# A two-layer graph network on one core: who writes the edges' one-hot columns, VectorE or ScalarE

## The chip, the cores and the metric

The kernel runs on one core of one Trainium2 chip. The metric is the device time of one execution in microseconds (us), the median of the runs shown. The engines are TensorE (PE, with its weight loads as PEld), VectorE (DVE), ScalarE (ACT), GpSimd (POOL) and SyncE (SP).

## The reference

There are 6250 nodes with 128 features, 200000 edges sorted by destination, and a 128-wide attribute for each edge. Cut to what matters:

```python
h = jnp.maximum(_layernorm(x), 0.0)
msg = relu(concat([h[src], edge_attr]) @ W_msg + b_msg)
summed = segment_sum(msg, dst)                       # the edges' messages, added per node
mean_msg = summed / maximum(counts, 1)
x = x + relu(_layernorm(concat([h, mean_msg]) @ W_upd + b_upd) * gamma + beta + h)
# second layer: two normalized graph convolutions (128 -> 16 -> 128) over the same edges
h = jnp.maximum(_layernorm(x), 0.0)
x = x + gcn(relu(gcn(h, W1, b1)), W2, b2)
```

## The kernel before, in words

**Tiling.** Edges are taken in 49 iterations (`NT`), one for each tile of 128 nodes. An iteration has 32 edge tiles of 128 edges (`TILES`), in 8 groups of 4 (`NG`, `GT`); the last has 7 groups. Every engine has a program of its own, in order, and `over_iterations` writes it out iteration by iteration (`k`) and, within it, slot by slot (`n`, one slot a group).

**A group's way.** GpSimd gathers the source nodes' rows by four indirect DMAs from a table of `h @ W_msg_top` (line 567), into one of 8 buffers; it waits for `joined`, so that it runs at most one iteration (8 groups) ahead of TensorE. TensorE multiplies the edges' attributes (`multiply_edges`, L1378) and adds the gathered rows (`join`, L1386). ScalarE turns the bank into messages (`messages`, L1214). TensorE then adds the messages to their nodes in `scatter` (L1408): each tile's 128 messages are multiplied by a 128x48 matrix `hot`, which has a one in row e at the column of edge e's destination, counted from the first destination of a pair of groups. This column number is `dst_loc`, set by `find_columns` (m = 0) on VectorE one iteration ahead. Before, VectorE writes `hot` in `edge_hots` (L798), one compare of 128x192 elements for a group of four tiles, in the middle of the slot before the one in which the group is joined. Iteration 0's groups are prepared in `begin()`, on VectorE too. `hot` has 4 buffers (`HB`).

**Beside it**, the same iterations count an adjacency matrix for the second layer: VectorE writes two windows' one-hot matrices a slot (`one_hots`: L805, L808, three each a window), TensorE multiplies them (`half`, L1395), and ScalarE copies a pair of windows out of PSUM and checks it (`copy_pair`: L1228 and L1232, each with a read of its accumulator). The node tile that is finished is updated in small steps spread over the slots: VectorE and ScalarE hand it to each other and to TensorE (`update`, `degree`; ScalarE's are L1239, L1245, L1254, L1257, L1260, L1263; TensorE's degree count is L1427).

**Order on ScalarE in slot n**: `messages(n)`, `copy_pair` of the pair before, `update`, `degree`. **On TensorE**: `multiply_edges(n+1)`, `half` twice, `scatter(n-1)`, `degree`, `update`, `join(n+1)`. **On VectorE**: small steps, first window, small steps, `edge_hots(n+1)`, small steps, second window, small steps. After the last iteration, TensorE, VectorE and ScalarE finish the second layer from the stored counts; GpSimd has no part in that.

Of the kernel before, what the change touches and what calls it, by code (L numbers as in the profile page):

```python
# [11 lines left out]
ACT = mybir.ActivationFunctionType  # L12
# [4 lines left out]
GT = 4  # L17
SG = 2
SPAN = 48
# [5 lines left out]
def gnn_kernel(nc, x, pairs, samples, src_l, dst_l, firsts, edges_T, W_msg, b_msg, W_upd, b_upd, gamma, beta, W1, b1, W2,  # L25
# [7 lines left out]
    NG = TILES // GT  # L33
# [7 lines left out]
    HB = 4  # L41
# [23 lines left out]
    with ctx:  # L65
# [3 lines left out]
        def sem(name):  # L69
            return ctx.enter_context(nc.semaphore(name))  # L70
# [31 lines left out]
        iota = sb("iota", [P, P])  # L102
        base_i = sb("base_i", [P, NT], I32)
        node_base, lag_base = sb("node_base", [P, NT]), sb("lag_base", [P, NT])
        ones = sb("ones", [P, 1])
# [18 lines left out]
        dst_loc = sb("dst_loc", [P, 2, TILES])  # L124
# [18 lines left out]
        hot = sb("hot", [P, HB, GT, SPAN])  # L143
# [48 lines left out]
        def at_least(eng, s, v):  # L192

            if not isinstance(v, int) or v > 0:
                eng.wait_ge(s, v)
# [68 lines left out]
        COLUMNS = 12  # L264
        DEG_DVE, U_DVE, U_ACT, U_PE = 4, 12, 5, 3
        SLOTS = 4

        def over_iterations(eng, emit):

            for k in range(NT):  # L270
                emit(k, k % 2, k // 2)
# [4 lines left out]
        def groups_of(k):  # L276

            if isinstance(k, int) and k >= NT:
                return [0] * NG
            return LAST_GROUPS + [0] * (NG - LG) if is_last(k) else [GT] * NG  # L280
# [5 lines left out]
        def pairs_before(k, n):  # L286

            if n == 0:
                return [(k - 1, PAIRS - 1)] if k else []
            return [(k, p) for p in pairs_at(k, n - 1)]  # L290

        def after(k, q, i, n):

            if n + 1 < NG:
                return (k, q, i, n + 1) if groups_of(k)[n + 1] else None
            return None if is_last(k) else (k + 1, 1 - q, i + q, 0)
# [106 lines left out]
        with nc.Block() as block:  # L403
# [171 lines left out]
            def _(dve):  # L575
# [160 lines left out]
                def find_columns(k, q, i, m):  # L736

                    d, inside = key_tmp[:, 0, :, :], key_tmp[:, 1, :, :]
                    tile = cell_of[:, q, :, :].bitcast(I32)
                    loc = dst_loc[:, q, :]  # L740
                    if m == 0:
                        dve.wait_ge(dst_in[q], i * 16 + 16)
                        ins = dve.tensor_tensor(loc.rearrange("p (s t) -> p s t", s=NS),
                                                dst_rows[:, q, :].rearrange("p (s t) -> p s t", s=NS),
                                                wide(firsts_f[:, bass.ds(k, 1), :].rearrange("p a s -> p (a s)"),
                                                     SG * GT), ALU.subtract)
                    elif m not in (4, 6):
                        dve.wait_ge(columns, k * COLUMNS + m)
                    if m == 1:
                        ins = dve.tensor_scalar(inside_span[:, :], loc, 0.0, None, ALU.is_ge)  # L750
                    if m == 2:
                        ins = dve.scalar_tensor_tensor(inside_span[:, :], loc, float(SPAN), inside_span[:, :],
                                                       ALU.is_lt, ALU.mult)
                    if m == 3:

                        ins = dve.scalar_tensor_tensor(inside_span[:, :], dst_rows[:, q, :], lag_base[:, bass.ds(k, 1)],
                                                       inside_span[:, :], ALU.is_ge, ALU.mult)
                    if m == 4:
                        dve.wait_ge(keys_in[q], i * 16 * WINDOWS + 16 * WINDOWS)
                        ins = dve.tensor_scalar(d, keys[:, q, :, :, 0], window_base_of(k), None, ALU.subtract)  # L760
                    if m == 5:
                        ins = dve.tensor_tensor(d, d, window_base[:, :, :], ALU.subtract)
                    if m == 6:

                        ins = dve.tensor_scalar(tile, keys[:, q, :, :, 1], 7, None, ALU.logical_shift_right)
                    if m == 7:
                        ins = dve.tensor_scalar(inside, d, 1.0, None, ALU.is_ge)
                    if m == 8:
                        ins = dve.scalar_tensor_tensor(inside, d, float(SUB + 1), inside, ALU.is_lt, ALU.mult)
                    if m == 9:  # L770
                        ins = dve.scalar_tensor_tensor(d, tile, float(SUB), d, ALU.mult, ALU.add)
                    if m == 10:
                        ins = dve.scalar_tensor_tensor(key_low[:, q, :, :], tile, float(-P), keys[:, q, :, :, 1], ALU.mult,
                                                       ALU.add)
                    if m == 11:
                        ins = dve.tensor_tensor(cell_of[:, q, :, :], d, inside, ALU.mult)
                    ins.then_inc(columns, 1)
# [16 lines left out]
                def edge_hots(k, q, i, n):  # L794

                    c = groups_of(k)[n]
                    at_least(dve, scattered, k * NG + (n + 1 - HB))
                    dve.tensor_tensor(hot[:, n % HB, 0:c, :], over(iota[:, 0:SPAN], c),  # L798
                                      wide(dst_loc[:, q, n * GT:n * GT + c], SPAN), ALU.is_equal).then_inc(hot_ready, 1)
# [181 lines left out]
                def emit(k, q, i):  # L981
                    dve.wait_ge(columns, k * COLUMNS + COLUMNS)
                    dve.sem_inc(stood, 1)
                    for n in range(NG):
                        between(k, q, i, n, 0)
                        windows = [2 * p + u for p in pairs_at(k, n) for u in range(2)]
                        for w in windows[0::2] if len(windows) < 4 else windows[0:2]:
                            one_hots(k, q, w)
                        between(k, q, i, n, 1)
                        ahead = after(k, q, i, n)  # L990
                        if ahead and ahead[0]:
                            edge_hots(*ahead)
                        between(k, q, i, n, 2)
                        for w in windows[1::2] if len(windows) < 4 else windows[2:4]:
                            one_hots(k, q, w)
                        between(k, q, i, n, 3)
# [151 lines left out]
            def _(act):  # L1148
# [62 lines left out]
                def messages(k, n, c):  # L1211
                    act.wait_ge(joined, k * NG + (n + 1))
                    at_least(act, scattered, k * NG + (n + 1 - HB))
                    act.activation(msgs[:, n % HB, 0:c, :], pm[n % 2][:, 0:c * D].rearrange("p (t f) -> p t f", f=D),  # L1214
                                   ACT.Relu).then_inc(msgs_ready, 1)

                def copy_pair(k, q, i, p):

                    act.wait_ge(half_done, k * WINDOWS + (2 * p + 2))
                    act.sem_inc(stood, 1)  # L1220
                    if p == 0 and not is_first(k, 2):

                        act.wait_ge(counted, k - 1)
                        act.sem_inc(stood, 1)
                        act.wait_ge(cells_stored[q], i * 16)
                        act.sem_inc(stood, 1)
                    pair = cell_banks[p % 2][:, :, 0:CELLS]
                    act.activation(cells[:, q, :, 2 * p:2 * p + 2, :].rearrange("p a w d -> p w a d"),  # L1228
                                   pair.rearrange("p w (a d) -> p w a d", d=SUB), ACT.Copy,
                                   accum_out=tally[:, q, 0, p:p + 1], saturate=False)  # L1230
                    at_least(act, pair_copied, k * PAIRS + p)
                    act.activation(over_junk[:, :, :], pair, ACT.Relu, bias=neg_exact[:, 0:1],  # L1232
                                   accum_out=tally[:, q, 1, p:p + 1]).then_inc(pair_copied, 1)
# [32 lines left out]
                def emit(k, q, i):  # L1266
                    for n, c in enumerate(groups_of(k)):
                        if c and k:
                            messages(k, n, c)
                        for b, p in pairs_before(k, n):  # L1270
                            copy_pair(b, b % 2, b // 2, p)
                        update(k, n)
                        degree(k, n)
# [16 lines left out]
                for t in range(2):  # L1290
                    last = act.activation(h2_late[:, t, :], x_sb[:, NT - 2 + t, :], ACT.Relu, bias=late[:, 12 + t:13 + t],
                                          scale=late[:, 10 + t:11 + t])
# [660 lines left out]
```

## Time and profile before

| what | us |
|---|---|
| median of 3 runs | 2188.43 (2182.57 to 2198.9) |
| the profiled execution, device time | 2182.96 |
| its span in the profile | 2180.4 |
| PE busy | 1857.0 |
| POOL busy | 1529.2 |
| DVE busy | 1482.6 |
| ACT busy | 1028.8 |

Busy time is the time in which an engine has an instruction under way; the time in which its sequencer prepares one is not in it. Times of single instructions are from the profiled execution, so they are set against its own time.

### The profile page before, as it was taken

How to read it: one execution, taken by the hardware profiler on the slowest of the kernel's cores; microseconds unless marked ns; L12 is line 12 of the kernel's file. 1: busy time of each engine (PE TensorE's matmuls, PEld its weight loads, DVE VectorE, ACT ScalarE, POOL GpSimd, SP SyncE). 2: the span in 40 equal slices, each digit the busy share in tenths (PEclk: the TensorE clock that was granted, in tenths of full speed). 3: DMA queues.
4: the chain of work that ended last, by engine and by line, in shares of the span. 5: the costliest groups of instructions: out<-in, count | busy, mean ns of one | idle time of the engine just before them, and what ended most of it. 6: DMA issues, size and time to landing. Idle time of an engine off the chain costs nothing.

```text
span 2180.4 us, 53847 instructions
## 1 busy us (share of the span) xinstructions
PE 1857.0 (85%) x16333; PEld 1421.5 (65%) x16333; DVE 1482.6 (68%) x7488; ACT 1028.8 (47%) x2348; POOL 1529.2 (70%) x1574
## 2 busy tenths in 40 slices
PE   5799888988888888888888888888888988888877
PEld 4577666666666666666666666666666666666666
DVE  7588667676666676676766767767766677767621
ACT  5366445455544454455545545545454445455300
POOL 7567777777777777777777777777777777777200
PEclk9999999999999999999999999999999999999998
DMA  7345444444444445445445445445446446445894
GB/s 197 89 122 155 120 135 131 119 135 135 119 136 139 119 137 145 117 136 150 119 136 154 118 132 164 118 136 164 117 137 168 118 136 173 119 137 157 309 364 173
DMA packets 282986, 320.86 MB, mean 147 GB/s; under 512 B 158059, under 2 KB 220693, under 8 KB 282694
## 3 DMA queue, kind: packets, MB, share of 16 engines
q1 hardware_dynamic: 224756, 211.14, 31.8%
q0 software_dynamic: 50016, 102.53, 18.0%
q10 hardware_dynamic: 7922, 3.71, 0.6%
q8 instruction: 133, 2.18, 0.4%
q14 instruction: 159, 1.30, 0.2%
HBM read 273.05 MB, written 44.15 MB: 145 GB/s over the span
## 4 chain that ended last, share of the span: by engine, by line
POOL 57%; issue 19%; PE 16%; DMA 3%; DVE 2%; ACT 1%; POOLq 0%; DVEq 0%; ACTq 0%
POOL work L567 57%; DMA work<-y_table,src_rows 3%; PE bank L1386 3%; PE bank L1378 2%; PE cell_banks L1395 2%; PE bank L1408 2%; PE cell_banks L1565 2%; PE bank L1565 1%; DVE cell_hot L805 1%; PE bank L1598 1%; DVE low_hot L808 1%; PE bank L1427 0%; PE bank L1501 0%; PE bank L1366 0%; PE bank L1365 0%
## 5 line engine op out<-in xcount | busy, mean ns | idle before, releaser
L567 POOL DMA_INDIRECT work<-y_table,src_rows x1531 | 1490.5, 974 | 493.6 <-issue 464.5
L805 DVE TENSOR_SCALAR cell_hot<-cell_key,cell_of 128x392 bf16<-128x392 f16 x2352 | 647.3, 329 | 9.2 <-PE cell_banks L1395 2.9
L1386 PE MATMUL bank<-work,wu_cat 128*128 128x512 f32 x766 | 450.3, 671 | 233.3 <-DMA work<-y_table,src_rows 232.3
L1228 ACT ACTIVATE cells<-cell_banks 128x784 fp8e4<-128x784 f32 x392 | 323.1, 824 | 568.1 <-PE cell_banks L1395 568.1
L1378 PEld LDWEIGHTS bank<-wm_bot,work 128*128 128x128 f32 x3126 | 445.0, 206 | 199.0 <-issue 198.9
L1395 PE MATMUL cell_banks<-cell_hot,low_hot 128*128 128x392 bf16 x2352 | 480.5, 342 | 10.8 <-DVE low_hot L808 10.6
L808 DVE TENSOR_SCALAR low_hot<-iota_b,key_low 128x128 bf16<-128x128 bf16 x2352 | 483.7, 277 | 0.0
L1378 PE MATMUL bank<-wm_bot,work 128*128 128x128 f32 x3126 | 446.9, 290 | 0.0
L1214 ACT ACTIVATE msgs<-bank 128x512 f32<-128x512 f32 x391 | 233.7, 598 | 419.3 <-PE bank L1386 396.8
L1408 PEld LDWEIGHTS bank<-hot,msgs 128*128 128x128 f32 x3126 | 403.4, 192 | 35.2 <-issue 7.2
L1408 PE MATMUL bank<-hot,msgs 128*128 128x48 f32 x3126 | 387.8, 267 | 5.4 <-DVE aggT L819 4.3
L1232 ACT ACTIVATE over_junk<-cell_banks,neg_exact 128x784 bf16<-128x784 f32 x392 | 355.6, 907 | 0.0
L1395 PEld LDWEIGHTS cell_banks<-cell_hot,low_hot 128*128 128x128 bf16 x2352 | 238.4, 102 | 143.0 <-issue 23.5
L1386 PEld LDWEIGHTS bank<-work,wu_cat 128*128 128x128 f32 x766 | 119.9, 197 | 269.4 <-DMA work<-y_table,src_rows 255.3
L906 DVE RECIPROCAL ut<-ut 128x1 f32<-128x1 f32 x47 | 7.7, 164 | 196.7 <-ACT ut L1260 191.8
L798 DVE TENSOR_TENSOR hot<-iota,dst_loc 128x192 f32<-128x192 f32 x391 | 133.1, 340 | 0.0
L819 DVE TENSOR_TENSOR aggT<-aggT,bank 128x48 f32 x196 | 39.6, 202 | 127.1 <-PE bank L1408 73.9
L845 DVE TENSOR_SCALAR ud<-bank 128x1 f32<-128x1 f32 x48 | 7.6, 158 | 114.5 <-PE bank L1450 111.4
L1232 ACT ACTIVATION_READ_ACCUMULATOR over_junk<-cell_banks,neg_exact 128x1 f32 x392 | 78.9, 201 | 0.0
L1228 ACT ACTIVATION_READ_ACCUMULATOR cells<-cell_banks 128x1 f32 x392 | 76.1, 194 | 0.0
L1427 PE MATMUL bank<-parts,cells 128*128 128x49 bf16 x2401 | 70.8, 185 | 0.0
L1427 PEld LDWEIGHTS bank<-parts,cells 128*128 128x128 fp8e4 x2401 | 70.7, 98 | 0.1
(246 smaller groups left out, 1190.2 us busy)
## 6 DMA issues: line engine op xcount, KB each, us to landing
work<-in_edges_T SPq DMA_DIRECT2D x195, 512.0 KB
adjacency<-cells SPq DMA_DIRECT2D x47, 784.0 KB
work<-y_table,src_rows POOLq DMA_INDIRECT x1531
keys<-in_pairs SPq DMA_DIRECT2D x784, 3.0 KB
work<-adjacency SPq DMA_DIRECT2D x15, 784.0 KB, 10.9
aggT<-adjacency SPq DMA_DIRECT2D x9, 784.0 KB, 9.5
spare<-adjacency SPq DMA_DIRECT2D x9, 784.0 KB, 9.7
hT<-adjacency SPq DMA_DIRECT2D x8, 784.0 KB, 9.3
```

The lines of the kernel that those rows point to most:

```text
L567: pool.indirect_dma_start(gathered[n][:, t, :], None, table[:, :], bass.IndirectOffsetOnAxis(ap=src_rows[:, q, n * GT + t:n * GT + t + 1], ...
L798: dve.tensor_tensor(hot[:, n % HB, 0:c, :], over(iota[:, 0:SPAN], c), wide(dst_loc[:, q, n * GT:n * GT + c], SPAN), ALU.is_equal).then_inc ...
L805: dve.tensor_scalar(cell_hot[:, w % HB, t, :], cell_key[:, :], cell_of[:, q, w, t:t + 1], None, ALU.is_equal)
L808: last = dve.tensor_scalar(low_hot[:, w % HB, t, :], iota_b[:, :], key_low[:, q, w, t:t + 1], None, ALU.is_equal)
L1214: act.activation(msgs[:, n % HB, 0:c, :], pm[n % 2][:, 0:c * D].rearrange("p (t f) -> p t f", f=D), ACT.Relu).then_inc(msgs_ready, 1)
L1228: act.activation(cells[:, q, :, 2 * p:2 * p + 2, :].rearrange("p a w d -> p w a d"), pair.rearrange("p w (a d) -> p w a d", d=SUB), ACT.Co ...
L1232: act.activation(over_junk[:, :, :], pair, ACT.Relu, bias=neg_exact[:, 0:1], accum_out=tally[:, q, 1, p:p + 1]).then_inc(pair_copied, 1)
L1378: last = pe.matmul(pm[n % 2][:, t * D:t * D + D], edge_in[:, at:at + P], wm_bot[:, :], start=t == 0, stop=False)
L1386: pe.matmul(pm[n % 2][:, 0:c * D], ident, gathered[n][:, 0:c, :].rearrange("p t f -> p (t f)"), start=False, stop=True).then_inc(joined, 1)
L1395: last = pe.matmul(cell_banks[p % 2][:, w % 2, 0:CELLS], low_hot[:, w % HB, t, :], cell_hot[:, w % HB, t, :], start=t == 0, stop=t == WK - 1)
L1408: last = pe.matmul(acc[:, 0:SPAN], msgs[:, b, t, :], hot[:, b, t, :], start=n % SG == 0 and t == 0, stop=ends and t == c - 1)
L1427: last = pe.matmul(upd[:, LOW:LOW + SPLIT + 1], in_tile[:, a, :], parts[0][:, a, :], start=a == 0, stop=a == NT - 1)
```

## The change

In `emit` of VectorE the call of `edge_hots` goes. ScalarE gets a function of that name and calls it in each slot behind `messages` and ahead of `copy_pair`. It writes the same matrix in another way, as max(0, 1 - |column - dst_loc|): four activations (Abs, one a tile, 128x48, since the bias is one number a partition) and one over the whole group (Relu with scale -1 and bias 1, 128x192, in place), which waits for the four by a semaphore of its own, `hot_apart`. The groups of iteration 0 stay on VectorE. The loop's other iterations, "from the second on", are all moved. `find_columns` gets a wait, so that `dst_loc` is not overwritten before ScalarE has read it.

```diff
@@ (VectorE) find_columns @@
                     if m == 0:
                         dve.wait_ge(dst_in[q], i * 16 + 16)
+                        if k >= 2:
+
+                            dve.wait_ge(hot_ready, (k - 1) * NG)
@@ (VectorE) emit @@
                         between(k, q, i, n, 1)
-                        ahead = after(k, q, i, n)
-                        if ahead and ahead[0]:
-                            edge_hots(*ahead)
                         between(k, q, i, n, 2)
@@ (ScalarE) @@
+                def edge_hots(k, q, i, n):
+
+                    c = groups_of(k)[n]
+                    at_least(act, scattered, k * NG + (n + 1 - HB))
+                    act.wait_ge(columns, k * COLUMNS + 1)
+                    for t in range(c):
+                        last = act.activation(hot[:, n % HB, t, :], iota[:, 0:SPAN], ACT.Abs,
+                                              bias=dst_loc[:, q, n * GT + t:n * GT + t + 1], scale=-1.0)
+                    last.then_inc(hot_apart, 1)
+                    act.wait_ge(hot_apart, k * NG + n + 1 - FIRST_HOTS)
+                    at_least(act, hot_ready, FIRST_HOTS)
+                    act.activation(hot[:, n % HB, 0:c, :], hot[:, n % HB, 0:c, :], ACT.Relu, bias=ones[:, 0:1],
+                                   scale=-1.0).then_inc(hot_ready, 1)
@@ (ScalarE) emit @@
                         if c and k:
                             messages(k, n, c)
+                        ahead = after(k, q, i, n)
+                        if ahead and ahead[0]:
+                            edge_hots(*ahead)
                         for b, p in pairs_before(k, n):
```

(`FIRST_HOTS` is `NG`, the 8 groups of iteration 0.)

## Rows read from the trace of the kernel before

**Rows 1.** The page, busy time of each engine over the span.
```profile
PE 1857.0 (85%) x16333; PEld 1421.5 (65%) x16333; DVE 1482.6 (68%) x7488; ACT 1028.8 (47%) x2348; POOL 1529.2 (70%) x1574
```

**Rows 2.** The waits: engine, line, waited for; us in total, times, longest.
```profile
ACT cells L1228 <- PE cell_banks L1395: 568.1, 389, 8.1
POOL work L567 <- issue: 474.1, 1533, 7.1
PEld bank L1386 <- DMA work<-y_table,src_rows: 255.3, 166, 5.7
POOL work L567 <- PE bank L1386: 7.9, 26, 0.3
```

**Rows 3.** The gathers' line, L567: duration ns min/median/max, first and last start.
```profile
L567 POOL DMA_INDIRECT work<-y_table,src_rows x1531: 941/947/1862, 69.0 to 2032.0; - x192
```

**Rows 4.** GpSimd in order of time near 110 us: start, us, [idle before].
```profile
109.04 0.95 POOL L567 DMA_INDIRECT work<-y_table,src_rows  x1 [0.30 <-issue]
117.11 1.04 POOL L567 DMA_INDIRECT work<-y_table,src_rows  x1 [7.12 <-issue]
```

**Rows 5.** Stretches: busy PE, PEld, DVE, ACT, POOL (x), PEclk, DMA share, GB/s.
```profile
100.00:200.00 100.00, 94.41 (x705) 68.02 (x705) 85.78 (x441) 62.77 (x141) 71.05 (x73) 0.97 0.43 123
1000.00:1100.00 100.00, 86.16 (x665) 65.65 (x664) 71.39 (x361) 52.50 (x120) 76.22 (x79) 0.98 0.54 147
```

**Rows 6.** The chain that ended last, in order of time, at three places.
```profile
185.36 1.27 PE bank L1427 x49
217.52 1.27 PE bank L1427 x49
...
2031.98 5.68 DMA work<-y_table,src_rows
...
2037.71 0.91 PE bank L1386 x2
```

**Rows 7.** ScalarE's groups by form: count | busy us, mean ns | idle before, releaser.
```profile
L1214 ACT ACTIVATE msgs<-bank 128x512 f32<-128x512 f32 x390 | 233.3, 598 | 419.3 <-PE bank L1386 396.8 <-PE bank L1366 20.2 <-issue 2.0
...
L1263 ACT ACTIVATE h_sb<-x_sb,ut 128x128 f32<-128x128 f32 x47 | 23.0, 488 | 1.1 <-DVE ut L909 1.1
...
L1257 ACT ACTIVATE ut<-uag,eps 128x1 f32<-128x1 f32 x47 | 13.7, 291 | 0.0
...
L1239 ACT ACTIVATE base_i<-ud 128x1 f32<-128x1 f32 x48 | 10.0, 208 | 0.0
...
L1181 ACT ACT_TABLE_LOAD x1 | 1.3, 1283 | 10.5 <-DVE moments L628 10.5
...
L1214 ACT ACTIVATE msgs<-bank 128x384 f32<-128x384 f32 x1 | 0.5, 491 | 0.0
```

**Rows 8.** ScalarE in order of time: four activations in a row, and one slot.
```profile
47.27 1.63 ACT L1189 ACTIVATE spare<-x_sb,shifts,scales 128x128 f32<-128x128 f32 x4
...
1007.23 0.60 ACT L1214 ACTIVATE msgs<-bank 128x512 f32<-128x512 f32 x1
1008.80 0.82 ACT L1228 ACTIVATE cells<-cell_banks 128x784 fp8e4<-128x784 f32 x1 [0.98 <-PE cell_banks L1395]
...
1010.41 0.20 ACT L1232 ACTIVATION_READ_ACCUMULATOR over_junk<-cell_banks,neg_exact 128x1 f32 x1
```

**Rows 9.** The moved compare's line, L798, on VectorE: duration ns min/median/max.
```profile
L798 DVE TENSOR_TENSOR hot<-iota,dst_loc x391: 296/345/396, 45.5 to 2035.6; 128x192 f32<-128x192 f32 x195, 128x144 f32<-128x144 f32 x1
```

**Rows 10.** Gathers that start under an L798: first, a long one, and last.
```profile
125.93 0.35 DVE L798 TENSOR_TENSOR hot<-iota,dst_loc 128x192 f32<-128x192 f32 x1
126.25 0.95 POOL L567 DMA_INDIRECT work<-y_table,src_rows  x1 [0.30 <-issue]
...
902.01 0.35 DVE L798 TENSOR_TENSOR hot<-iota,dst_loc 128x192 f32<-128x192 f32 x1
902.08 1.25 POOL L567 DMA_INDIRECT work<-y_table,src_rows  x1 [0.30 <-issue]
...
2022.64 0.35 DVE L798 TENSOR_TENSOR hot<-iota,dst_loc 128x192 f32<-128x192 f32 x1
2022.81 1.11 POOL L567 DMA_INDIRECT work<-y_table,src_rows  x1 [0.30 <-issue]
```

**Rows 11.** Gathers that start under VectorE's L805: the first and the last.
```profile
122.20 1.05 POOL L567 DMA_INDIRECT work<-y_table,src_rows  x1 [0.30 <-issue]
...
2028.09 1.08 POOL L567 DMA_INDIRECT work<-y_table,src_rows  x1 [0.30 <-issue]
```

More of the change, by code:

```diff
@@ L266, in gnn_kernel @@
         SLOTS = 4
+        hot_apart = sem("m_hot_distances")
+        FIRST_HOTS = NG
         def over_iterations(eng, emit):
```

## The prediction

> **What bounds the kernel now.** I read the busy times first, and they mislead: PE is busy 85% of the span, POOL 70%, DVE 68%, ACT 47% [rows 1]. The waits say more. POOL's only large entry is "issue", 474.1 us over 1533 instructions, 0.31 us each: the gap between a gather and the next while its sequencer prepares it. For TensorE the page puts just 7.9 us on POOL in 26 waits, none over 0.3 us, which is no more than the usual gap. TensorE in turn sits idle 255.3 us in 166 waits for gathered rows [rows 2]. So GpSimd never stops: a gather takes 947 ns in the middle, and there are 1531 of them in the loop [rows 3]. It stands still once, for 7.12 us ahead of 117.11 us, where it is one iteration ahead of TensorE [rows 4]. From there to the last gather at 2032.0 us lie 1531 - 32 = 1499 gathers, so 1498 pitches in 1914.9 us, 1.278 us each, or **40.9 us an iteration** of 32. The chain then goes from the last gather's landing to TensorE's join at 2037.71 us and on through the second layer, without GpSimd [rows 6].
>
> The others have room. Right after 117 us TensorE has eight groups to catch up; there it is busy 94.41 us in 100, and an iteration takes it 217.52 - 185.36 = 32.2 us [rows 5, 6]. That is its own pace. In the middle of the run it is at 86.16 us in 100, VectorE at 71.39, ScalarE at 52.50 and POOL at 76.22, which with the 0.30 us gaps is all of its time [rows 5]. The end therefore moves by two things alone: a change in the gathers' pitch, or an engine that needs over 40.9 us an iteration.
>
> **What VectorE loses.** The loop's compares go: 391 less the 8 of iteration 0 are 383, at 345 ns [rows 9], 132 us of work. VectorE waits elsewhere, so of itself that is worth 0.
>
> **What ScalarE gets.** 383 groups of five activations. No row is a 128x48 activation from SBUF with a pointer as bias. I build it: 128 columns more cost 598 - 491 = 107 ns, so 0.84 ns a column; one column with a pointer bias takes 291 ns [rows 7]. That gives 291 + 47 x 0.84 = 330 ns for the Abs and 291 + 191 x 0.84 = 451 ns for the Relu. Four in a row take 1.63 us where one takes 480 [rows 8] (the 488 ns row [rows 7] is of the same form), so each pair overlaps by about 0.10 us. Four Abs: 3 x 0.23 + 0.33 = 1.02 us; the Relu waits for the last one and adds 0.45 and some 0.05 for the semaphore. **1.5 us a group**, 12.0 us an iteration. The bounds: below, with no pointer at all, 208 ns for one column [rows 7] and the same slope, so four in 3 x 0.15 + 0.25 and a Relu of 0.37, 1.07 us without a wait; above, four at 488 ns without overlap and a Relu like the 598 ns one, 2.55 us.
>
> The Trainium skill (ScalarE: Activation LUTs, What ACT_TABLE_LOAD costs) gives 280 ns + 0.833 ns a column with a pointer bias and 93 ns of overlap. By that the group would cost 3 x 0.227 + 0.32 + 0.44 = 1.44 us, an estimate; the rows above agree with its parts.
>
> ScalarE now has 1028.8 us in 49 iterations, 21.0 each [rows 1], beginning and end included. With 12.0 it has 33.0 of 40.9 us (bounds 29.6 and 41.4). Where do the 1.5 us lie in a slot? `messages` ends at 1007.83 us and the copy waits for TensorE until 1008.80, 0.98 us later [rows 8]; over the run this idle time is 568.1 us in 389 waits, 1.46 us a slot [rows 2]. The five activations fall into just this hole. The copy behind them starts up to 0.5 us late, TensorE needs that pair's bank only two pairs on, and the `hot` is needed a slot later. In the catch-up after 117 us a slot of ScalarE becomes 0.60 + 1.5 + 1.81 (1008.80 to 1010.61) = 3.9 us, near TensorE's 4.0 (32.2 / 8): the catch-up gets somewhat slower, GpSimd's 5.1 us a group is still not reached. Worth 0. If that cover is gone (ScalarE above 40.9), each us more costs 47 us.
>
> **The waits added.** `find_columns` waits for `hot_ready` of groups that ScalarE finished in slot 6 of the iteration before the last one; VectorE at that point depends on TensorE's slot 0, which needs ScalarE's slot 7. It never binds: 0. The wait for `columns` is a whole iteration old: 0. `hot_apart` is in the 1.5 us. Behind ScalarE's five stand its copy and the steps that VectorE waits for; the delay of up to 0.5 us meets buffers of two pairs. No DMA is issued or moved.
>
> **What the gathers get.** This is the only term that counts. Of the 1497 gathers from 120 us on I noted what VectorE was running when each began. 127 begin under an L798 (the first and the last of them in [rows 10]), and last 1.025 us on average; the closer the compare's start lies to the gather's, the longer: 1.25 us where they are 0.07 us apart, as if the gather stood until the compare was done [rows 10]. The 499 that begin under an L805 take 0.992 us (the first and the last in [rows 11]); unhindered it is 947 ns [rows 3]. Without the compare some other work of VectorE stands at that place, or none. If always L805: 127 x 0.033 = 4 us gained; if always nothing: 127 x 0.078 = 10 us. I take **8 us**, nearer to the second, since VectorE also has more idle time. Upper bound: all 378 gathers that touch an L798 anywhere take 1.003 us; 378 x 0.056 = 21 us. Lower bound 0: the delay only changes its cause.
>
> The Trainium skill (SBUF — State Buffer, Who interferes with whom) says that a VectorE instruction with two SBUF inputs shuts out a GpSimd instruction that reads SBUF, while ScalarE waits for nobody. The L798 has two such inputs, and the gather reads its indices there; the long rows agree.
>
> **Sum.** 2180.4 - 8 = 2172.4 us of span; outside the span lie 2182.96 - 2180.4 = 2.6, so 2175.0. The median of the runs is 1.0025 times the profiled one: **2180 us**.
>
> **Rivals.**
> *A, nothing (20%).* The gathers take their 0.974 us (mean) under other VectorE work: 2188. For it: the 8 us are a difference of averages. Against: the 1.25 us row.
> *B, ScalarE becomes the bound (9%, slower).* At over (40.9 - 21.0) / 8 = 2.49 us a group. At the upper bound of 2.55 it needs 41.4 us an iteration, 0.5 x 47 = 24 us more: 2212; with the copy waiting again behind it, 1 us an iteration, 2260. Against: every row puts an activation of this size at 0.3 to 0.5 us with overlap.
> *C, table loads (2%, slower).* If Abs were not in the loaded table, each return to Sqrt would load twice; three places an iteration, 6 x 1.283 us [rows 7] = 7.7 us, so 33.0 + 7.7 = 40.7, on the edge of 40.9; with a wait at each load as long as the load itself 48.4, +7.5 x 47 = 353 us: 2540. The trace shows one load for Relu, Copy and Sqrt together [rows 7], and no Abs. The Trainium skill (ScalarE: Activation LUTs, Table sets: the hidden batching unit) states that abs is in every set; no row of before bears on it.
> *D, the handing over (6%, slower).* Steps that VectorE awaits from ScalarE come late by 1.5 us each, five an iteration in a row: 7.5 us on 32.2 gives 39.7, still under 40.9; only with 2 us more does it count, +0.8 x 47 = 38 us: 2226.
> *E, more than thought (5%).* All contention with the gathers goes with the compares, 21 us or more: 2165 or below.
>
> **How the numbers follow.** The forecast has 58%, A 20%. The range takes in A and E's edge and the begin of B and D: 2160 to 2206, which leaves out about 2 in 10. A difference of about 1% (22 us) is what can be told from none here. Faster by over 1%: E's half and noise, 0.05. Slower: B, C, D less what falls within 1%, and noise, 0.13. Same: 0.82.
>
> **What would show it.** Right: POOL's waits are still all "issue"; the gathers' mean falls from 0.974 to about 0.968; ACT busy rises by 500 to 560 us (383 x 1.47 us, less what overlaps); the idle time ahead of L1228 falls from 568 us to under 200; one table load; DVE busy falls by 130. Wrong: POOL waits for PE's L1386 by over 1 us, many times, or an L1228 with no idle time before it, or more than one table load. What would make the prediction wrong is an activation in this place that costs above 2.4 us a group.

## The result, and the profile after

The changed kernel takes 2168.79 us (median of 5 runs, 2165.18 to 2174.25) against 2188.43 us before (2182.57 to 2198.9): a ratio of 0.991, 95% interval 0.989 to 0.993. That is 19.6 us less, where the prediction had 8; the time lies inside its range of 2160 to 2206 us.

Its page, busy time of each engine, which answers to [rows 1]:

```profile
span 2172.4 us, 56191 instructions
...
PE 1875.9 (86%) x16333; PEld 1438.7 (66%) x16333; DVE 1413.1 (65%) x7105; ACT 1524.9 (70%) x4262; POOL 1505.5 (69%) x1574
```

ScalarE has 496 us more, VectorE 70 less, and POOL 24 less, though its 1574 instructions are the same. The costliest groups that matter (count | busy, mean ns | idle before, releaser):

```profile
L569 POOL DMA_INDIRECT work<-y_table,src_rows x1531 | 1466.7, 958 | 507.1 <-issue 478.1
...
L1225 ACT ACTIVATE hot<-iota,dst_loc 128x48 f32<-128x48 f32 x1531 | 383.5, 328 | 0.0
L1244 ACT ACTIVATE cells<-cell_banks 128x784 fp8e4<-128x784 f32 x392 | 320.2, 817 | 71.5 <-PE cell_banks L1414 69.0
...
L1230 ACT ACTIVATE hot<-hot,ones 128x192 f32<-128x192 f32 x383 | 174.2, 455 | 12.4
```

The gather (line 569 now) has a mean of 958 ns; the page of before gives 1490.5 us of busy time for it and 974 ns. The 16 ns times 1531 are the 24 us. The new activations take 328 and 455 ns. ScalarE's idle time ahead of the copy, 568.1 us before [rows 2], is 71.5.

One slot of ScalarE, in order of time (start us, us), which answers to [rows 8]:

```profile
1002.28 0.60 ACT L1216 ACTIVATE msgs<-bank 128x512 f32<-128x512 f32 x1 [1.33 <-PE bank L1405]
1002.77 1.00 ACT L1225 ACTIVATE hot<-iota,dst_loc 128x48 f32<-128x48 f32 x4
1003.80 0.45 ACT L1230 ACTIVATE hot<-hot,ones 128x192 f32<-128x192 f32 x1
1004.25 0.82 ACT L1244 ACTIVATE cells<-cell_banks 128x784 fp8e4<-128x784 f32 x1
```

From 1002.77 to 1004.25 us the five activations take 1.48 us, and they lie where ScalarE waited for TensorE before. The waits of the changed kernel (us in total, times, longest):

```profile
POOL work L569 <- issue: 487.7, 1537, 19.5
...
PEld bank L1405 <- DMA work<-y_table,src_rows: 231.1, 139, 6.0
...
POOL work L569 <- PE bank L1405: 6.7, 22, 0.3
```

GpSimd is still the bound: TensorE waits for gathered rows, and GpSimd waits for TensorE nowhere over 0.3 us, but for one standstill near the beginning, of 19.5 us here and 7.12 us before [rows 4]. That one hides half of the gain in this pair of profiles: the loop's gathers take 24 us less, GpSimd stands still 12.4 us more, and with 1.4 us more ahead of the first gather and 2.1 behind the start of the last the spans differ by only 8.0 us. What lies behind that is settled with the experiments.

### The profile page after: what moved, and what is told of

It reads as the page before. It is cut to its first block, busy times and chain, and to the rows that moved or that the text cites. A ratio compares the mean times of both kernels' runs of the same rounds, so it can differ in the third digit from the quotient of the medians.

```text
span 2172.4 us, 56191 instructions
## 1 busy us (share of the span) xinstructions
PE 1875.9 (86%) x16333; PEld 1438.7 (66%) x16333; DVE 1413.1 (65%) x7105; ACT 1524.9 (70%) x4262; POOL 1505.5 (69%) x1574
## 4 chain that ended last, share of the span: by engine, by line
POOL 57%; issue 19%; PE 15%; DMA 4%; DVE 3%; ACT 1%; POOLq 0%; DVEq 0%; ACTq 0%; SPq 0%
POOL work L569 57%; DMA work<-y_table,src_rows 4%; PE bank L1405 2%; PE bank L1397 2%; PE cell_banks L1414 2%; PE cell_banks L1584 2%; PE bank L1427 2%; PE bank L1584 1%; DVE cell_hot L810 1%; PE bank L1617 1%; DVE low_hot L813 1%; PE bank L1384 0%; PE bank L1446 0%; PE bank L1385 0%; PE bank L1520 0%
## 5 line engine op out<-in xcount | busy, mean ns | idle before, releaser
L569 POOL DMA_INDIRECT work<-y_table,src_rows x1531 | 1466.7, 958 | 507.1 <-issue 478.1
L810 DVE TENSOR_SCALAR cell_hot<-cell_key,cell_of 128x392 bf16<-128x392 f16 x2352 | 656.2, 333 | 20.3 <-PE cell_banks L1414 14.4
L1397 PEld LDWEIGHTS bank<-wm_bot,work 128*128 128x128 f32 x3126 | 450.3, 208 | 201.3 <-issue 201.3
L813 DVE TENSOR_SCALAR low_hot<-iota_b,key_low 128x128 bf16<-128x128 bf16 x2352 | 494.2, 279 | 0.0
L1397 PE MATMUL bank<-wm_bot,work 128*128 128x128 f32 x3126 | 452.0, 292 | 0.0
L1225 ACT ACTIVATE hot<-iota,dst_loc 128x48 f32<-128x48 f32 x1531 | 383.5, 328 | 0.0
L1244 ACT ACTIVATE cells<-cell_banks 128x784 fp8e4<-128x784 f32 x392 | 320.2, 817 | 71.5 <-PE cell_banks L1414 69.0
L1230 ACT ACTIVATE hot<-hot,ones 128x192 f32<-128x192 f32 x383 | 174.2, 455 | 12.4
```

The costliest lines, as they stand in the source:

```text
L569: pool.indirect_dma_start(gathered[n][:, t, :], None, table[:, :], bass.IndirectOffsetOnAxis(ap=src_rows[:, q, n * GT + t:n * GT + t + 1], ...
L810: dve.tensor_scalar(cell_hot[:, w % HB, t, :], cell_key[:, :], cell_of[:, q, w, t:t + 1], None, ALU.is_equal)
L813: last = dve.tensor_scalar(low_hot[:, w % HB, t, :], iota_b[:, :], key_low[:, q, w, t:t + 1], None, ALU.is_equal)
L1225: last = act.activation(hot[:, n % HB, t, :], iota[:, 0:SPAN], ACT.Abs, bias=dst_loc[:, q, n * GT + t:n * GT + t + 1], scale=-1.0)
L1230: act.activation(hot[:, n % HB, 0:c, :], hot[:, n % HB, 0:c, :], ACT.Relu, bias=ones[:, 0:1], scale=-1.0).then_inc(hot_ready, 1)
L1397: last = pe.matmul(pm[n % 2][:, t * D:t * D + D], edge_in[:, at:at + P], wm_bot[:, :], start=t == 0, stop=False)
```

## The experiments

**The beginning, and the changed kernel again.** No edit; the changed kernel and the kernel before were each run and profiled once more.

> The changed kernel once more, as the yardstick of this chip. All theories: ratio to the kernel before 0.989 to 0.993, gathers' mean 0.956 to 0.958 us, one standstill of GpSimd near the beginning. If the 19.5 us standstill of the first profile came from TensorE's lower clock in the first 100 us and not from the change, it is near 7 us here where the granted clock of the beginning is full.

> The kernel before once more, for a second profile of it. Theory P (the compare explains the gathers' gain): gathers' mean 0.970 to 0.972 us as in the run with both, the unhindered median 944 ns as in the later profiles; the first profile's 947 ns is then a difference between executions, worth 3 ns x 1531 = 5 us. Rival N: 0.974 us and 947 ns again, so that the change moves the unhindered gather too. On the beginning: GpSimd's one standstill is 12 to 16 us here as in the other later profiles, not 7.1; if it is 7 again, the change lengthens it.

The changed kernel gave 2170.23 us, ratio 0.9922 (0.9908 to 0.9935), gathers' mean 957 ns. The kernel before gave 2188.46 us, ratio 0.9994 (0.9975 to 1.0013). The gathers' line in its second profile (duration ns min/median/max), and then GpSimd's largest wait (us in total, times, longest):

```profile
L567 POOL DMA_INDIRECT work<-y_table,src_rows x1531: 940/944/1862, 71.0 to 2038.3; - x192
```

```profile
POOL work L567 <- issue: 481.8, 1536, 14.1
```

The mean is 972 ns, and the median 944, not the 947 of [rows 3]. So 2 to 3 ns of the first pair's 16 were a difference between executions of the same kernel. The standstill is 14.1 us in this one without the change, 16.2 in the changed kernel's second profile. It goes roughly with TensorE's clock. The stretch from 60 to 130 us of the changed kernel's first profile, and then of the first profile before (busy PE, PEld, DVE, ACT, POOL, then the granted clock, DMA share, GB/s):

```profile
60.00:130.00 70.00, 58.44 (x272) 40.94 (x272) 36.11 (x177) 21.55 (x49) 30.51 (x32) 0.73 0.26 67
```

```profile
60.00:130.00 70.00, 56.86 (x375) 37.58 (x374) 47.88 (x235) 28.71 (x60) 41.37 (x42) 0.93 0.33 88
```

At 0.73 of full clock (a mix of both levels, 1.2 and 2.4 GHz) TensorE gets through 272 matmuls in 70 us, at 0.93 through 375. GpSimd stands still until TensorE has joined the first group of iteration 1. That join, in the changed kernel and then in the one before:

```profile
128.21 1.02 PE L1405 MATMUL bank<-work,wu_cat 128*128 128x512 f32 x2
```

```profile
115.31 1.02 PE L1386 MATMUL bank<-work,wu_cat 128*128 128x512 f32 x2
```

The next gather begins 0.78 us behind its end in both, at 130.01 and 117.11 us. In the second profile of before the clock there is 0.83. What lowers it was not tried. No run shows that the change lengthens the beginning: without ScalarE's part the standstill is 7.1 to 16.2 us in five profiles (16.2 in the run without any compare, below), with it 7.6 to 19.5 in eight.

**The compare taken out, with nothing in its place.** VectorE's compare of the loop is left out and ScalarE gets nothing: the matrix keeps the values of iteration 0, so the results are not the reference's.

```diff
                     at_least(dve, scattered, k * NG + (n + 1 - HB))
+                    if k:
+                        dve.sem_inc(hot_ready, 1)
+                        return
                     dve.tensor_tensor(hot[:, n % HB, 0:c, :], over(iota[:, 0:SPAN], c),
```

> The kernel before, with VectorE's compare of the loop left out and nothing in its place (the matrix holds iteration 0's values, so the scatter's results are not the reference's). Theory P (the compare holds the gathers up): gathers' mean 0.956 us, ratio 0.989 to 0.992, as the changed kernel has it. Rival S (ScalarE's five activations cost something that the gain hides): this one is faster than the changed kernel by what they cost, over 5 us. Rival N (the lower mean is a difference between executions, not of the change): mean 0.970 us or above, ratio 0.998 to 1.002.

Measured: 2174.44 us, ratio 0.9933 (0.9912 to 0.9955), a little above the 0.989 to 0.992 that were expected, which the interval still touches. The gathers:

```profile
L567 POOL DMA_INDIRECT work<-y_table,src_rows x1531 | 1465.3, 957 | 505.8 <-issue 477.7
```

957 ns, as in the changed kernel. So all the gain comes from the compare that is no longer there, and ScalarE's 558 us of activations (383.5 + 174.2) cost nothing: their own run is not slower than this one.

**The compare added again.** The changed kernel, with VectorE's compare of 128x192 as well, at its old place, into `unused`, a part of a tile that the loop doesn't need.

```diff
                         between(k, q, i, n, 1)
+                        ahead = after(k, q, i, n)
+                        if ahead and ahead[0]:
+                            c, at = groups_of(ahead[0])[ahead[3]], ahead[3] * GT
+                            at_least(dve, unused_done, (ahead[0] - 1) * NG + ahead[3])
+                            dve.tensor_tensor(unused[:, 0:c, :], over(iota[:, 0:SPAN], c),
+                                              wide(dst_loc[:, ahead[1], at:at + c], SPAN), ALU.is_equal)\
+                               .then_inc(unused_done, 1)
                         between(k, q, i, n, 2)
```

> The changed kernel, and VectorE does the compare of 128x192 as well, at its old place, into room that nothing reads. Theory P: gathers' mean back at 0.974 us, ratio 0.998 to 1.002, since ScalarE's part costs nothing. Rival S: above 1.003, since it has both costs. Rival N: 0.991, no difference from the changed kernel.

Measured: 2185.39 us, ratio 0.9988 (0.9974 to 1.0002). The compare and the gathers on its page:

```profile
L571 POOL DMA_INDIRECT work<-y_table,src_rows x1531 | 1486.4, 971 | 501.5 <-issue 471.0
...
L1001 DVE TENSOR_TENSOR stats<-iota,dst_loc 128x192 f32<-128x192 f32 x383 | 130.5, 341 | 0.0
```

The mean is back at 971 ns and the time at that of before. Against the changed kernel's second run on the same chip this is 14 ns a gather, 14 x 1531 = 21 us of gathers. The spans of the two profiles differ by only 17 us, since the standstill is 12.5 us here and 16.2 there; the medians differ by 15 us (2185.39 and 2170.23).

**The same time of VectorE in another form.** As before, with a sum over 4 x 48 elements instead of the compare: one tensor from SBUF in place of two.

```diff
-                            dve.tensor_tensor(unused[:, 0:c, :], over(iota[:, 0:SPAN], c),
-                                              wide(dst_loc[:, ahead[1], at:at + c], SPAN), ALU.is_equal)\
-                               .then_inc(unused_done, 1)
+                            dve.tensor_reduce(unused[:, 0:c, 0:1].rearrange("p t a -> p (t a)"),
+                                              over(iota[:, 0:SPAN], c), AX.X, ALU.add).then_inc(unused_done, 1)
```

> As the run before, but VectorE's extra instruction is a sum over 4 x 48 elements with one input from SBUF in place of the compare with two. It takes VectorE nearly as long (0.25 to 0.35 us). Theory P1 (it is the second SBUF input that holds gathers up): gathers' mean 0.955 to 0.960 us, ratio 0.990 to 0.993, as without it. Rival P2 (any instruction of VectorE of that length at that place holds them up, or shifts the others onto their starts): mean 0.970 to 0.975, ratio 0.997 to 1.001.

Measured: 2170.51 us, ratio 0.992 (0.9907 to 0.9933).

```profile
L571 POOL DMA_INDIRECT work<-y_table,src_rows x1531 | 1468.3, 959 | 502.6 <-issue 471.3
...
L1001 DVE TENSOR_REDUCE stats<-iota 128x4 f32<-128x192 f32 x383 | 129.1, 337 | 0.0
```

The two instructions take 341 and 337 ns, stand at the same place and come as often; one costs the gathers 14 ns each, the other 2. It is the form of the instruction, not VectorE's time. Sorted by when the extra instruction begins, seen from the gather (my own count over each trace from 120 us on, number of gathers and mean us):

```
the extra instruction ...              compare        sum
is under way as the gather begins      138, 1.031     121, 0.970
begins up to 0.10 us after it           19, 1.267      16, 0.947
begins 0.10 to 0.24 us after it         16, 1.098      26, 0.979
begins later in the gather             215, 0.957     227, 0.955
```

A compare holds a gather up when it is under way at the gather's start or begins in the next 0.24 us, and hardly later. The Trainium skill (SBUF — State Buffer, Who interferes with whom) states that a VectorE instruction with two SBUF inputs contends with a GpSimd instruction that reads SBUF, and that a tensor_reduce never contends. Both runs agree.

**Four comparisons with a number a partition.** On VectorE, in place of the compare, in the kernel before; this would save ScalarE the work.

```diff
+                    if k:
+                        for t in range(c):
+                            last = dve.tensor_scalar(hot[:, n % HB, t, :], iota[:, 0:SPAN],
+                                                     dst_loc[:, q, n * GT + t:n * GT + t + 1], None, ALU.is_equal)
+                        last.then_inc(hot_ready, 1)
+                        return
```

> The kernel before, with the loop's compare written as four comparisons of 128x48 with one number a partition (one tensor input from SBUF each), still on VectorE. Theory P1 (the second tensor input from SBUF is what holds a gather up): gathers' mean 0.956 to 0.962 us and ratio 0.991 to 0.995, the gain of the changed kernel without ScalarE's work. Rival (comparisons with a number a partition hold gathers up as the first windows' ones do, 0.977 us of those that begin under them): mean 0.962 to 0.968, ratio 0.995 to 0.999.

Measured: 2219.49 us, ratio 1.0139 (1.0109 to 1.0169), so 33 us slower than before. Both expectations fell. Its gathers, and then the two instructions in order of time around one that is held up:

```profile
L567 POOL DMA_INDIRECT work<-y_table,src_rows x1531 | 1518.8, 992 | 499.9 <-issue 470.6
```

```profile
1009.05 0.70 DVE L800 TENSOR_SCALAR hot<-iota,dst_loc 128x48 f32<-128x48 f32 x4
1009.50 1.20 POOL L567 DMA_INDIRECT work<-y_table,src_rows  x1 [0.30 <-issue]
```

The gather that begins at 1009.50 us, 0.25 us before the last of the four ends, takes 1.20 us. The mean rises by 20 ns over the second profile of before (972), 31 us over 1531 gathers. Reading only one tensor from SBUF is thus not enough to keep out of the way. Two more runs asked whether it is the form again, or the longer time of four instructions: the changed kernel with four sums of 48 elements, or with the four comparisons, beside it in `unused`.

```diff
+                            for t in range(c):
+                                last = dve.tensor_reduce(unused[:, t, 0:1], iota[:, 0:SPAN], AX.X, ALU.add)
+                            last.then_inc(unused_done, 1)
```

```diff
+                            for t in range(c):
+                                last = dve.tensor_scalar(unused[:, t, :], iota[:, 0:SPAN],
+                                                         dst_loc[:, ahead[1], at + t:at + t + 1], None, ALU.is_equal)
+                            last.then_inc(unused_done, 1)
```

> The changed kernel, and at VectorE's old place four sums over 48 elements, as many instructions and nearly as long as the four comparisons that made the kernel slower. Theory F (the form of the instruction decides, not VectorE's time): gathers' mean 0.957 to 0.963 us, ratio 0.991 to 0.994. Rival T (some 1 us more of VectorE in a group is what shifts or holds the gathers up): 0.975 us or more, ratio 1.00 or above.

> As the run before with the four comparisons of 128x48 with one number a partition in place of the four sums, into room that nothing reads; ScalarE still writes the matrix. Theory F: gathers' mean 0.990 us, as in the run in which they stood in the compare's place, ratio 1.010 to 1.016. Rival (it was the matrix being ready later that made that run slower, not the gathers): mean below 0.965 us and ratio 0.990 to 0.994.

The four sums gave 2169.05 us, ratio 0.9918 (0.9892 to 0.9944):

```profile
L571 POOL DMA_INDIRECT work<-y_table,src_rows x1531 | 1462.3, 955 | 505.9 <-issue 472.0
...
L1002 DVE TENSOR_REDUCE stats<-iota 128x1 f32<-128x48 f32 x1531 | 196.9, 189 | 0.0
```

The four comparisons gave 2217.07 us, ratio 1.0131 (1.0107 to 1.0156):

```profile
L571 POOL DMA_INDIRECT work<-y_table,src_rows x1531 | 1518.7, 992 | 501.6 <-issue 470.3
...
L1002 DVE TENSOR_SCALAR stats<-iota,dst_loc 128x48 f32<-128x48 f32 x1531 | 275.5, 260 | 0.0
```

The comparisons add 37 ns a gather over the sums, with 79 us more of VectorE's time in the whole run; the single compare of 130.5 us cost 14 ns where the sum of 129.1 us cost 2. The time is not the cause, the form is. It isn't the matrix being ready later either, since ScalarE writes it here. The section of the Trainium skill named above counts tensor_scalar among the operations that can enter a mode that takes the port shared with GpSimd; these runs agree, but no trace shows the mode itself.

**Two compares.** The kernel before with a second compare, into `unused`, right behind the first.

```diff
+                    if k:
+                        at_least(dve, unused_done, (k - 1) * NG + n)
+                        dve.tensor_tensor(unused[:, 0:c, :], over(iota[:, 0:SPAN], c),
+                                          wide(dst_loc[:, q, n * GT:n * GT + c], SPAN), ALU.is_equal)\
+                           .then_inc(unused_done, 1)
```

> The kernel before with a second compare of 128x192, into room that nothing reads, right behind each of the loop's. Theory P: the first costs the gathers 14 ns each (0.971 against 0.957 us of mean), so the second brings them to 0.985 to 0.992 us, 20 to 30 us more in all, ratio 1.009 to 1.014. Rival (a compare costs only where it starts in a dense stretch, and a second one behind it finds the gather already under way): below 0.978, ratio under 1.005.

Measured: 2232.16 us, ratio 1.0201 (1.0176 to 1.0226), gathers' mean 998 ns, both above what either theory gave (0.992 us and 1.014 at most). The second compare costs 26 ns a gather over the second profile of before, the first had cost 14 to 15 (972 against 957 and 958). They don't just add up. A likely reason, not tried by itself, is that a gather that waits for the first then waits for the second as well. One of the longest, in order of time:

```profile
1200.83 0.33 DVE L895 SCALAR_TENSOR_TENSOR u_sb<-u_sb,uag,gm_sb 128x128 f32<-128x128 f32 x1
1200.91 1.91 POOL L569 DMA_INDIRECT work<-y_table,src_rows  x1 [0.30 <-issue]
1201.10 0.34 DVE L800 TENSOR_TENSOR hot<-iota,dst_loc 128x192 f32<-128x192 f32 x1
1201.36 0.34 DVE L804 TENSOR_TENSOR stats<-iota,dst_loc 128x192 f32<-128x192 f32 x1
1201.63 0.33 DVE L899 SCALAR_TENSOR_TENSOR u_sb<-u_sb,ut,bank 128x128 f32<-128x128 f32 x1
1201.89 0.77 DVE L812 TENSOR_SCALAR cell_hot<-cell_key,cell_of 128x392 bf16<-128x392 f16 x3
```

It takes 0.97 us more than the median's 0.94, as if it stood from its start at 1200.91 until 1201.88. Until then VectorE's instructions follow one another without a gap, and the fifth begins at 1201.89. Whether a gather waits for the last instruction of such a sequence is not settled. In the kernel before, with one compare:

```profile
480.81 0.34 DVE L888 SCALAR_TENSOR_TENSOR u_sb<-u_sb,uag,gm_sb 128x128 f32<-128x128 f32 x1
480.89 1.35 POOL L567 DMA_INDIRECT work<-y_table,src_rows  x1 [0.30 <-issue]
481.07 0.35 DVE L798 TENSOR_TENSOR hot<-iota,dst_loc 128x192 f32<-128x192 f32 x1
481.34 0.34 DVE L892 SCALAR_TENSOR_TENSOR u_sb<-u_sb,ut,bank 128x128 f32<-128x128 f32 x1
```

Here the gather takes 0.40 us more than the median of its trace, as if it stood until 481.29, just ahead of the instruction from 481.34 to 481.68 us, and did not wait for that one.

**How much room ScalarE has.** The changed kernel with three, and with six, more activations of 128x48 a group, into `unused`.

```diff
                                    scale=-1.0).then_inc(hot_ready, 1)
+                    at_least(act, unused_done, (k - 1) * NG + n)
+                    for t in range(6):
+                        last = act.activation(unused[:, t, :], iota[:, 0:SPAN], ACT.Abs,
+                                              bias=dst_loc[:, q, n * GT + t % c:n * GT + t % c + 1], scale=-1.0)
+                    last.then_inc(unused_done, 1)
```

> The changed kernel with three more Abs activations of 128x48 a group on ScalarE, into room that nothing reads, behind the Relu: 3 x 0.23 + 0.1 = 0.8 us a group, 6.4 an iteration, so that ScalarE has 31.1 + 6.4 = 37.5 us of the 40.4 that GpSimd needs. Theory (GpSimd is the bound, ScalarE has cover up to there): ratio 0.991 to 0.996, no change from the changed kernel by over 0.3%. Rival (ScalarE's steps that others wait for are already near the edge): above 1.00.

> As before with six more: 6 x 0.23 + 0.1 = 1.5 us a group, 12 an iteration, so 31.1 + 12 = 43.1 us of ScalarE against 40.4 of GpSimd. Theory: ScalarE becomes the bound; at least 2.7 x 47 = 127 us more than the changed kernel (2297 us, ratio 1.05), and GpSimd waits for TensorE's join in turn. With 1 to 2 us of waits an iteration on top 2340 to 2390. If GpSimd's descriptors were not the bound and ScalarE had more room than counted: below 2200.

Three more cost nothing: 2167.84 us, ratio 0.9906 (0.9872 to 0.9939). Six more gave 2234.49 us, ratio 1.0211 (1.0178 to 1.0245). The middle of the run, with three and then with six:

```profile
1000.00:1100.00 100.00, 85.92 (x666) 65.56 (x665) 68.97 (x351) 89.25 (x280) 75.62 (x81) 0.98 0.49 144
```

```profile
1000.00:1100.00 100.00, 86.65 (x630) 64.62 (x628) 65.92 (x337) 99.16 (x332) 74.94 (x79) 0.92 0.48 144
```

ScalarE is busy 89.25 us in 100, then 99.16. The gathers of the run with six, and then GpSimd's waits for TensorE's join:

```profile
L571 POOL DMA_INDIRECT work<-y_table,src_rows x1531: 938/944/1372, 72.0 to 2050.7; - x192
```

```profile
POOL work L571 <- PE bank L1412: 26.7, 77, 2.1
```

GpSimd now waits up to 2.1 us for a join, where the changed kernel's longest was 0.3.

The last gather begins at 2050.7 us, 29 later than in the changed kernel's first profile (2021.9), and the end of the run lies 2230.1 - 2050.7 = 179 us behind that, where the changed kernel has 2172.4 - 2021.9 = 151: by my reading of the traces TensorE's last join ends 36 us behind the start of the last gather, against 9 in the changed kernel, so the loop has fallen behind its gathers. The expected 127 us were twice too many; measured are 64 over the changed kernel's second run. The error is in ScalarE's sum. By my count over the traces the six take 1.36 us a group, not 1.5, and from 200 to 2000 us ScalarE is busy 76% of the time, 30.7 us an iteration, where I had 31.1 from the mean over the whole run. That gives 30.7 + 8 x 1.36 = 41.6 against GpSimd's 40.4, and 1.2 x 47 = 56 us.

## Why the prediction was right or wrong, point by point

**What bounds the kernel: right.** GpSimd's gathers set the pace before and after; its waits are still "issue", as was named. Every run without overloaded ScalarE follows the gathers' mean: 955 to 961 ns at 0.991 to 0.993, 971 and 972 at 0.999, 992 at 1.013 and 1.014, 998 at 1.020.

**ScalarE's part: right.** 1.5 us a group were worked out and 1.48 measured; 330 and 451 ns for the two forms, 328 and 455 measured. They fell into the hole ahead of the copy: its idle time went from 568.1 to 71.5 us, where under 200 was named. Busy time rose by 496 us, a little under the 500 to 560 named. The formula of the Trainium skill (ScalarE: Activation LUTs, What ACT_TABLE_LOAD costs) gave 320 and 440, within 4%.

**VectorE's part.** 130 us less busy time was named, 70 were seen: the compare overlapped with its neighbours and part of its 133 us was never VectorE's alone. The freed time itself moved nothing: the sum in the compare's place takes as long, and that kernel is as fast as the changed one (2170.51 us).

**The added waits: 0, right.** The changed kernel is no slower than the one without any compare.

**The gathers' term: the direction right, the size not.** The step "127 begin under an L798", with 8 us of a possible 4 to 10, was too small. The gathers' mean was to fall to 968 ns and fell to 958, and adding the compare again cost the gathers 21 us. What failed is that the step counted only gathers that begin under a compare, and put at nothing those that a compare meets just behind their start. The table of the two runs has both, against the sum at the same place. The first kind comes to 138 x 0.061 = 8 us, which is the term as predicted; the second to 19 x 0.320 + 16 x 0.119 = 8 us, and these were missing. Of the other 5 us, 3 are what the sum itself costs (959 against 957 ns), and 2 are not placed.

The other value used, 0.992 us for gathers that begin under L805, can't be blamed on compares just behind them: by my count 379 of them touch no compare and take 0.992 us all the same. In the changed kernel gathers that begin under that line take 0.975. Why is open.

The upper bound, all 378 gathers that touch a compare against 947 ns, gave 21 us. That it agrees is in part luck: with the sum in the compare's place the gathers that touch it still take 0.961 us in the mean of the table, not 0.944, so some of what the bound counted has other causes. Rival E had the size, at 5%, but not the mechanism. It said that all contention goes with the compares, but much of the delay stays: in the changed kernel the mean, 958 ns, is still 14 ns above the median, which is 21 us over 1531 gathers. Its longest gather begins under the windows' compares, which VectorE kept:

```profile
867.87 0.78 DVE L810 TENSOR_SCALAR cell_hot<-cell_key,cell_of 128x392 bf16<-128x392 f16 x3
868.12 1.37 POOL L569 DMA_INDIRECT work<-y_table,src_rows  x1 [0.30 <-issue]
```

**The sum.** The span came out at 2172.4 us, as worked out, and that is luck: 24 us less of gathers and 12.4 us more of standstill at a low clock of TensorE. The medians of all runs show the gain better, 19.6 us.

**The rivals.** A (nothing) fell with the compare added again. B's limit of 2.49 us a group lies between what costs nothing (1.48 + 0.7, from three more) and what costs 64 us (1.48 + 1.4, from six): right. C: the changed kernel's profile has one table load, as before, so Abs needs none of its own. D (the handing over): three more activations delay all those steps further and cost nothing.

## What to carry to other kernels

Where GpSimd issues indirect gathers back to back and is the bound, look in order of time at what VectorE runs as each gather begins; an instruction on VectorE that is hidden for VectorE can be paid for by the gathers. Move such work to ScalarE, or give it a form that doesn't hold the gather up, and measure the form: the comparison with a number a partition looked harmless and cost more. When counting how many instructions one touches, take all that overlap and then split them by where they meet; those that begin under it are only a part.

## What the runs showed of the hardware that was not expected

- A gather of 0.94 us is held up by a compare that is under way at its start (1.031 us) or begins in the 0.24 us behind it (1.267 and 1.098); a compare that begins later costs nearly nothing (0.957 us against 0.955 with a sum).
- Four float32 comparisons of 128x48 with a number a partition take 260 ns each and cost the gathers 37 ns more each than four sums of the same size (189 ns each).
- Several VectorE instructions that follow one another can hold one gather: 1.91 us in place of 0.94.
- The windows' compares with one tensor input, which stayed on VectorE, seem to hold gathers up as well: in the changed kernel gathers that begin under L810 take 0.975 us in the mean and 1.37 at most. No run takes them away.
- From 60 to 130 us, around the first gathers of the loop, TensorE's granted clock was between 0.73 and 0.93 from one profile to the next, and GpSimd's first standstill went roughly with it: 7.1 us at 0.93 and 7.6 at 0.88, then 12.5 twice at 0.85, 13.7 to 16.3 in eight profiles at 0.78 to 0.83, and 19.5 at 0.73.
